# Fourth attention of a four-layer block: high and low halves of K and V a step apart, values laid out with zeros between heads

## What was changed

The pieces of K and V get new steps (`HALVES`). In a step GpSimd now copies the high part before it normalizes, and VectorE makes the low part one step later than GpSimd its high part. V lies in SBUF as 192 columns for each pair of heads: 64 of the first head, 64 zeros, 64 of the second; the zeros are written once, before the attention. The first head's product takes columns 0 to 127 and the second's 64 to 191, and both accumulate into the same 256 columns, of which all 128 rows are useful; ScalarE and VectorE take them with one instruction each for a pair. The low part of K is kept in the memory of K's low weights.

```diff
--- before.py
+++ after.py
@@ -1182,8 +1182,7 @@
 
     BODY = [(4, "nT", 0), (5, "nT", 1), (6, "qT", 0), (8, "qT", 1), (10, "qT", 2), (13, "qT", 3)]
     PRO = NRD = len(BODY)
-    K_AT = {7: 0, 9: 1, 11: 2, 14: 3}
-    V_AT = {2: (0, 2), 3: (0, 3), 10: (1, 0), 12: (1, 1)}
+    HALVES = {3: ("v", 0, 2), 4: ("v", 0, 3), 6: ("k", 1, 0), 8: ("k", 1, 1), 10: ("k", 1, 2), 11: ("v", 1, 0), 13: ("v", 1, 1), 14: ("k", 1, 3)}
 
     with ExitStack() as ctx:
         A = Alloc(nc, ctx, name)
@@ -1199,6 +1198,7 @@
         gb = sb("gb", [P, 2, D])
         gate_sb = sb("gate", [P, 1])
         QT = hl("QT", [P, H, S])
+        V = hl("V", [P, TB, NGR, 3 * dh])
         k_in, v_in = sem("k_in"), sem("v_in")
         kh_done, kl_done, vh_done, vl_done = (sem(n) for n in ("kh_done", "kl_done", "vh_done", "vl_done"))
 
@@ -1240,13 +1240,15 @@
             def pool_work(pool):
                 for y in QT:
                     pool.memset(y[:, :, :].bitcast(F32), 0.0)
+                for y in V:
+                    for t in range(TB):
+                        pool.memset(y[:, t, :, dh:2 * dh].bitcast(F32), 0.0)
 
             load_split(nc, name + "w", (), 1, loads, vector_first, scalar_first, pool_work)
 
         n_sb = sb("n", [P, TB, D])
         nT = hl("nT", [P, KC, S])
-        KT = hl("KT", [P, 8, S])
-        V = hl("V", [P, TB, HD])
+        KT = [sb("KT_hi", [P, 8, S], F32R), w["k"][1][:, :, :].rearrange("p k (c s) -> p (k c) s", s=S)]
         p_sb = [sb(f"p{q}", [P, TB, S]) for q in range(4)]
         nm, rs, ri = (sb(n, [P, 4, TB]) for n in ("nm", "rs", "ri"))
         pT = [[sb(f"pT{h}{q}", [P, KC, S], F32R) for q in range(4)] for h in ("hi", "lo")]
@@ -1266,16 +1268,17 @@
         def done_by(kind, part=0):
             return [r[1:] for r in BODY].index((kind, part)) + 1
 
-        def halves_at(h, last):
-            found = []
-            if h in K_AT and not last:
-                found.append(("k", 1, K_AT[h]))
-            if h in V_AT and not (last and V_AT[h][0]):
-                found.append(("v", *V_AT[h]))
-            return found
-
-        def v_part(part):
-            return part % 2, slice(512 * (part // 2), 512 * (part // 2) + 512)
+        def half_at(h, last):
+            kind, turn, part = HALVES.get(h, ("", 1, 0))
+            return ("", 0, 0) if last and turn else (kind, turn, part)
+
+        def v_of(y, part):
+            t, half = part % 2, part // 2
+            return y[:, t, 4 * half:4 * half + 4, :].rearrange("p g (e d) -> p g e d", d=dh)[:, :, 0:3:2, :]
+
+        def v_raw_of(part):
+            t, half = part % 2, part // 2
+            return v_raw[:, t, 512 * half:512 * half + 512].rearrange("p (g e d) -> p g e d", e=2, d=dh).bitcast(F32)
 
         def x_of(i, b):
             at = TB * (i + b)
@@ -1346,10 +1349,10 @@
                     wait(pe, pl_done, i, lo, H, s + 1)
                     if h % 8 == 0:
                         wait(pe, vl_done, i, lo, 4, 4 * (s // H) + 2 + h // 4)
-                    out = o_ps[g % 2][:, (h % 2) * S:(h % 2 + 1) * S]
+                    e = h % GH
                     for kc in range(KC):
-                        mm = mm3(pe, out, [a[:, kc, (h // 2) * P:(h // 2 + 1) * P] for a in V], [a[s % 4][:, kc, :] for a in pT],
-                                 kc == 0, kc == KC - 1)
+                        mm = mm3(pe, o_ps[g % 2][:, 0:S], [a[:, kc, g, dh * e:dh * e + P] for a in V], [a[s % 4][:, kc, :] for a in pT],
+                                 e == 0 and kc == 0, e == 1 and kc == KC - 1)
                     mm.then_inc(pv_done, 1)
 
                 def project(i, lo, nxt):
@@ -1422,9 +1425,7 @@
                     wait(act, pv_done, i, lo, H, turn * H + (g + 1) * GH)
                     if g == 0:
                         wait(act, out_ready, i, lo, 1, turn)
-                    for e in range(2):
-                        ins = act.activation(OT[0][64 * e:64 * e + 64, g, :], o_ps[g % 2][64 * e:64 * e + 64, e * S:(e + 1) * S], ACT.Copy)
-                    ins.then_inc(oh_done, 1)
+                    act.activation(OT[0][:, g, :], o_ps[g % 2][:, 0:S], ACT.Copy).then_inc(oh_done, 1)
 
                 def round_(i, lo, a, pos, kind, part):
                     bank = r_ps[pos % 2]
@@ -1479,10 +1480,7 @@
 
                 def o_lo(i, lo, turn, g):
                     wait(v, oh_done, i, lo, NGR, turn * NGR + g + 1)
-                    for e in range(2):
-                        r = slice(64 * e, 64 * e + 64)
-                        ins = v.tensor_tensor(OT[1][r, g, :], o_ps[g % 2][r, e * S:(e + 1) * S], OT[0][r, g, :].bitcast(F32), ALU.subtract)
-                    ins.then_inc(ol_done, 1)
+                    v.tensor_tensor(OT[1][:, g, :], o_ps[g % 2][:, 0:S], OT[0][:, g, :].bitcast(F32), ALU.subtract).then_inc(ol_done, 1)
 
                 def residual(i, lo, turn):
                     wait(v, out_ready, i, lo, 1, turn + 1)
@@ -1509,8 +1507,7 @@
 
                 def v_lo(i, lo, turn, part):
                     wait(v, vh_done, i, lo, 4, 4 * turn + part + 1)
-                    t, c = v_part(part)
-                    v.tensor_tensor(V[1][:, t, c], v_raw[:, t, c].bitcast(F32), V[0][:, t, c].bitcast(F32), ALU.subtract).then_inc(vl_done, 1)
+                    v.tensor_tensor(v_of(V[1], part), v_raw_of(part), v_of(V[0], part).bitcast(F32), ALU.subtract).then_inc(vl_done, 1)
 
                 for part in range(4):
                     k_lo(0, 0, 0, part)
@@ -1537,8 +1534,11 @@
                             inverse(i, lo, h + 2)
                         for pos, kind, part in rounds_at(h, last):
                             round_(i, lo, PRO, pos, kind, part)
-                        for kind, turn, part in halves_at(h, last):
-                            (k_lo if kind == "k" else v_lo)(i, lo, turn, part)
+                        kind, turn, part = half_at(h - 1, last)
+                        if kind == "k":
+                            k_lo(i, lo, turn, part)
+                        if kind == "v":
+                            v_lo(i, lo, turn, part)
                         if h == 3 and lo > 0:
                             residual(i, lo, -1)
 
@@ -1587,10 +1587,9 @@
                     pool.tensor_copy(KT[0][:, c, :], k_raw[:, c, :].bitcast(F32)).then_inc(kh_done, 1)
 
                 def v_hi(i, lo, turn, part):
-                    t, c = v_part(part)
                     wait(pool, v_in, i, lo, 16, 16 * (turn + 1))
                     wait(pool, pv_done, i, lo, H, H * turn - H + (16 if part >= 2 else 8))
-                    pool.tensor_copy(V[0][:, t, c], v_raw[:, t, c].bitcast(F32)).then_inc(vh_done, 1)
+                    pool.tensor_copy(v_of(V[0], part), v_raw_of(part)).then_inc(vh_done, 1)
 
                 norm(0, 0, 0)
                 for part in range(4):
@@ -1603,12 +1602,15 @@
                 def body(i, lo, hi):
                     last = hi == B - 1
                     for h in range(H):
+                        kind, turn, part = half_at(h, last)
+                        if kind == "k":
+                            k_hi(i, lo, turn, part)
+                        if kind == "v":
+                            v_hi(i, lo, turn, part)
                         if not (last and h + 2 >= H):
                             normalize(i, lo, h + 2)
                         if h == 0 and not last:
                             norm(i, lo, 1)
-                        for kind, turn, part in halves_at(h, last):
-                            (k_hi if kind == "k" else v_hi)(i, lo, turn, part)
                         if h == 9 and lo > 0:
                             add_bias(i, lo, -1)
```

## The program it belongs to

```python
def _L3_xattn_ref(x, context, ln_gamma, ln_beta, w_q, w_kv, w_out, b_out, gate):
    xn = _layernorm(x, ln_gamma, ln_beta)
    q = (xn @ w_q).reshape(B, SQ, NUM_HEADS, DIM_HEAD)
    kv = context @ w_kv
    k, v = jnp.split(kv, 2, axis=-1)
    k = k.reshape(B, SK, NUM_HEADS, DIM_HEAD)
    v = v.reshape(B, SK, NUM_HEADS, DIM_HEAD)
    scores = jnp.einsum('bqhd,bkhd->bhqk', q * SCALE, k)
    attn = jax.nn.softmax(scores, axis=-1)
    out = jnp.einsum('bhqk,bkhd->bqhd', attn, v).reshape(B, SQ, INNER)
    out = out @ w_out + b_out
    return out * jnp.tanh(gate[0])
...
    x = x + jnp.tanh(g_xattn[3]) * _L3_xattn_ref(_layernorm(x, axis=-1), ctx_1024, ...)
```

## Baseline

| what | before |
|---|---|
| median of 3 runs | 3364.77 us (3358.12 to 3366.07) |
| the profiled execution | 3355.87 us, its span 3354.1 us |
| granted TensorE clock, mean of the execution | 0.878 |
| TensorE matmul busy | 2648.1 us, 79% of the span |
| VectorE busy | 1604.1 us, 48% |
| ScalarE busy | 1274.1 us, 38% |
| GpSimd busy | 1249.8 us, 37% |
| normalization of the weights (`att_p<-att_p,att_ri`), x128 | 132.8 us, 1040 ns each; GpSimd idle before them 296.9 us |

### Its profile

One profiled execution on the slowest core, in us unless ns is written; L12 is line 12 of the kernel. 1 busy time (PEld: TensorE's weight loads), 2 busy tenths in 40 slices (PEclk: granted clock), 3 DMA queues, 4 the chain that ended last, 5 costly groups with the idle time before them and its releaser, 6 DMA issues. The chain is left out here.

```text
span 3354.1 us, 56001 instructions
## 1 busy us (share of the span) xinstructions
PE 2648.1 (79%) x18080; PEld 2408.9 (72%) x18080; DVE 1604.1 (48%) x3706; ACT 1274.1 (38%) x3125; POOL 1249.8 (37%) x1203
## 2 busy tenths in 40 slices
PE   5673497499899999399968899992777777799893
PEld 4563386399888888289967788882777777688882
DVE  3665454566534444455522344334666666342232
ACT  3221143145443333154533344432555555433331
POOL 0012652743217560400046555133444443265313
PEclk9885698599889999699958999996888889799996
DMA  3031353200003341200026333141101010032212
GB/s 109 0 126 45 107 186 106 63 21 21 16 15 120 117 133 40 74 14 21 8 76 225 104 108 115 43 132 68 39 26 35 30 38 1 26 122 96 85 61 88
DMA packets 139056, 239.82 MB, mean 72 GB/s; under 512 B 17680, under 2 KB 89644, under 8 KB 136608
## 3 DMA queue, kind: packets, MB, share of 16 engines
q1 hardware_dynamic: 65536, 134.62, 12.9%
q10 hardware_dynamic: 59424, 64.09, 5.7%
q0 software_dynamic: 13824, 37.53, 3.6%
HBM read 162.35 MB, written 73.79 MB: 70 GB/s over the span
## 5 line engine op out<-in xcount | busy, mean ns | idle before, releaser
L562 ACT ACTIVATE moe_act<-moe_gu 128x256 f32<-128x256 f32 (+1 forms) x431 | 189.6, 440 | 617.6 <-PE moe_gu L95 617.6
L321 POOL TENSOR_TENSOR moe_wlo<-moe_raw,moe_whi 128x768 fp32r<-128x768 f32 (+1 forms) x170 | 340.6, 2004 | 36.6 <-issue 12.9
L853 DVE TENSOR_TENSOR moe_h<-moe_act,moe_gu 128x256 f32<-128x256 f32 x321 | 134.9, 420 | 372.7 <-ACT moe_act L562 355.9
L93 PE MATMUL moe_yp<-moe_whi,moe_hThi 128*128 (+1 forms) x926 | 291.9, 315 | 8.3 <-DVE moe_hTlo L869 8.1
L350 POOL DMA_INDIRECT moe_whi<-rows_y,moe_slot_r x144 | 139.0, 965 | 407.9 <-DMA rows_y<-moe_y 365.2
L93 PE MATMUL moe_gu<-moe_whi,moe_xThi 128*128 (+2 forms) x706 | 282.0, 399 | 0.1
L95 PE MATMUL moe_gu<-moe_whi,moe_xTlo 128*128 (+2 forms) x706 | 265.4, 376 | 0.0
L94 PE MATMUL moe_gu<-moe_wlo,moe_xThi 128*128 (+2 forms) x706 | 264.8, 375 | 0.0
L319 POOL CAST moe_whi<-moe_raw 128x768 fp32r<-128x768 f32 (+1 forms) x170 | 152.4, 896 | 300.8 <-DMA moe_raw<-in_moe_w 300.2
L95 PE MATMUL moe_yp<-moe_whi,moe_hTlo 128*128 (+1 forms) x926 | 261.6, 283 | 0.0
L94 PE MATMUL moe_yp<-moe_wlo,moe_hThi 128*128 (+1 forms) x926 | 261.3, 282 | 0.0
(11 more groups left out here) (491 smaller groups left out, 8157.2 us busy)
## 6 DMA issues: line engine op xcount, KB each, us to landing
moe_raw<-in_moe_w SPq DMA_DIRECT2D x118, 384.0 KB, 3.2
moe_raw<-in_moe_w SPq DMA_DIRECT2D x52, 512.0 KB, 4.5
moe_xr<-rows_x ACTq DMA_DIRECT2D x69, 256.0 KB, 2.8
rows_y<-moe_y ACTq DMA_DIRECT2D x69, 256.0 KB, 2.1
rows_x<-att_zeros SPq DMA_DIRECT2D x16, 512.0 KB, 6.2
kd<-moe_wlo ACTq DMA_DIRECT2D x32, 256.0 KB, 3.6
vd<-moe_wlo ACTq DMA_DIRECT2D x32, 256.0 KB, 3.8
w_wk_hi<-kd SPq DMA_DIRECT2D x8, 1024.0 KB, 4.8
```

The costliest lines, as they stand in the source:

```text
L93: pe.matmul(out, lhs[0], rhs[0], start=first, stop=False, **kw)
L321: pool.tensor_tensor(lo_, cols, hi_.bitcast(F32), ALU.subtract).then_inc(w_done, 1)
L562: act.activation(act_sb[i % 2][:, :], gu[i % 2][:, 0:HC], func).then_inc(act_done, 1)
L853: v.tensor_tensor(h_sb[i % 2][:, :], act_sb[i % 2][:, :], gu[i % 2][:, HC:2 * HC], ALU.mult).then_inc(h_done, 1)
```

## Expected

No engine was full; the order of work, with VectorE waiting for GpSimd's copies, set the pace. From 3365 us, 80 us for the wait and 2 us for the joined reads gave 3283 us, range 3248 to 3318 us.

## Measured

New time over old: 0.9614, so faster.

The kernel after takes 3234.16 us (median of 4 runs, 3229.52 to 3240.58), the kernel before 3365.42 us in the same comparison (3358.12 to 3368.84). The ratio is 0.9614, with a 95% interval of 0.9588 to 0.9640: 131 us faster. The forecast was 3283 us, 82 us faster, with a range that ended at 3248 us.

A forecast was written before the change was run, and what follows sets the result against it.

The forecast's parts named there:

- The wait of VectorE for GpSimd's copies: Fourth attention, before K and V low parts: about 126 us in the loop, of which 80 us come back.
- the cap: Attention loop: TensorE has only 17.3 us without a matmul in 64 us, so 10 us gained each batch.
- The joined output reads: Attention output: joining two reads halves 53.5 us of VectorE and about as much of ScalarE, mostly off path; 2 us.
- whole step of lead: Attention loop: giving GpSimd's copy a step of lead takes VectorE's wait away; 80 us in all.
- The way to the slower side: Attention loop: 60 copies of 0.61 us delay normalization and TensorE, 3402 us; slower by over 0.3% had 0.04.
- What the prediction took as unchanged: TensorE's number of matmuls and columns stays the same; zeros are written while GpSimd has nothing else to do.

## Looking back

### Why the prediction was wrong

The direction and the main mechanism were right, and two terms of the sum were too small. The change gave 131 us where 82 were forecast.

**The wait of VectorE for GpSimd's copies: right in kind, too small in size.** The prediction said that VectorE, which takes its work in order, stood still until GpSimd had normalized and then copied, for about 126 us in the loop, and that 80 us of it would come back. The trace after shows the wait gone (77.0 to 0.0 us before V pieces, 57.2 to 9.3 us before K pieces). With the new schedule alone, V and the output reads left as they were, the kernel took 3261.9 us against 3368.1 us: 106 us, 26 more than the term. This is the main cause of the measured outcome. The wait was indeed not worth its full length, as the prediction said: VectorE's wait for TensorE's scores grew from 16.6 to 43.5 us in the loop, and a kernel that still waited 46.9 us before its V pieces (the old steps with only the copy put ahead of the normalization) took 3246.4 us, no more than the same kernel with the lag too and without that wait (3248.7).

**The step that failed there is the cap.** The prediction argued that TensorE has only 17.3 us without a matmul in 64 us, that part of this serves other waits, and took 10 us for each batch. That treats busy time as work that cannot shrink. It was busy time at a granted clock of 0.89. With the new schedule alone, and nearly as many matmuls (2114 against 2124), a window in the middle of the attention went from 392 to 305 us. TensorE's time without a matmul fell by 47.7 us, some 7.6 us in each of its 6.3 batches, which is inside the 10 us. The other 39.3 us came from its busy time, 302.1 to 262.8 us, at a clock of 1.00. The prediction had put this part at nothing. TensorE's room, too, was larger than its idle time: eight idle matmuls in each step of the kernel before, some 85 us of work in such a window by an estimate, left the time at 1.0003 of what it was and TensorE still without a matmul for 41.7 of 394 us, where it had 89.9 of 392; the clock rose from 0.89 to 0.98. The Trainium skill ("Perfetto Trace Analysis", Identifying the Most-Contended Engine) says that the matmul busy share is not a good measure of how near a kernel is to its limit, since pipelined matmuls look smaller in the trace. The traces agree that the share misleads, but here for another reason: at the low clock the 302.1 us of 392 looked larger than the work was.

**The joined output reads: wrong by more than ten times.** The prediction said that halving 53.5 us of VectorE and as much of ScalarE was "mostly off the path" and counted 2 us. The layout with its reads alone took the kernel from 3368.1 to 3329.2 us, 39 us, and on top of the new schedule it gave 28 us. With VectorE's read alone split again the kernel took 3256.4 us, 22 us more than the 3234.2 of the kernel after; with ScalarE's alone 3239.1 us, which is within the runs' spread. Of the 26.9 us that the second read costs VectorE, then, 22 us (by the medians) to 25 us (by one profiled execution of each) are on the path of the kernel after. The profile before gives a hint why: in the window of 392 us VectorE was busy 250.2 us, 64%, which looks like room; but of the 141.8 us left, 98.5 were its own halt for the copies. Busy or halted in its own order, VectorE filled 89% of the stretch. That it set the pace of the kernel before is argued from this sum and not shown, and the sum overstates it, since some of the halt stood where VectorE later waited for TensorE.

Both misses were needed to leave the range: the sum with 106 us for the schedule, or with 28 us for the reads (what they gave on top of the schedule), gives 3257 us either way, inside it.

**The lag of a step is one of two ways to take the wait away, not the only one.** The prediction gave the credit to the "whole step of lead". With the low part put back into the same step, the copy still first, the kernel took 3249.5 us, 15 us more than with the lag, and the waits were 0.2 us before V and 0.7 us before K. With the lag alone in the kernel before it took 3293.7 us, with waits of 0.2 and 1.1 us. The order alone, on the old steps and with the new layout, took 3246.4 us, where the layout without it took 3329.2. In front of the normalization the copy has no inverse to wait for; behind it, it waits for VectorE's inverse of that same step, and VectorE waits back for the copy.

**The way to the slower side did not come.** The prediction priced it at 3402 us: copies in front of the normalization delay it, and TensorE waits for that. GpSimd had the time: ahead of its normalizations it waited 295.7 us for VectorE's inverses before and still 140.1 us after.

**What the prediction took as unchanged was unchanged.** TensorE's matmuls are the same in number and columns, and writing the zeros took 2 us of GpSimd ahead of a 22 us idle time.

### What to carry to other kernels

Before calling an engine's time off the path, add to its busy time the waits that its own order makes it sit out. If the sum nearly fills the stretch, as it did here for an engine busy 64%, test a shorter or longer instruction on that engine: here 26.9 us of VectorE were worth 22 to 25. Look also at what each wait would meet once it is gone. Do not cap a gain by TensorE's idle time when the granted clock of the stretch is below 1.00; put idle matmuls into the kernel and see what it can hide. When one engine copies and another subtracts, let the copy go ahead of work that waits for the second engine, before thinking of a lag.

### What the runs showed of the hardware

**VectorE's subtractions and GpSimd's operations lengthen each other when both work in SBUF.** In the kernel after, a low part of V on VectorE takes 0.67 us, or 1.43 us when it starts while GpSimd normalizes; a normalization takes 1.04 us, or 1.41 us when it starts behind VectorE's subtraction. GpSimd and VectorE in the kernel after, one timeline each:

```profile
2412.98 0.61 POOL L1592 CAST att_V_hi<-w_wv_hi 128x512 fp32r<-128x512 f32 x1
2413.91 1.04 POOL L1554 TENSOR_TENSOR att_p<-att_p,att_ri 128x512 f32<-128x512 f32 x1 [0.32 <-DVE att_ri L1475]
...
2428.88 1.41 POOL L1554 TENSOR_TENSOR att_p<-att_p,att_ri 128x512 f32<-128x512 f32 x1 [2.15 <-DVE att_ri L1475]
```

```profile
2414.07 1.43 DVE L1510 TENSOR_TENSOR att_V_lo<-w_wv_hi,att_V_hi 128x512 fp32r<-128x512 f32 x1
...
2428.71 0.67 DVE L1506 TENSOR_TENSOR w_wk_lo<-w_wk_hi,att_KT_hi 128x512 fp32r<-128x512 f32 x1
```

The first subtraction starts at 2414.07, GpSimd ends at 2414.95, and the subtraction ends 0.55 us later. The normalization of 2428.88 is longer by 0.37 us, with VectorE's subtraction running to 2429.38. In each pair the one that started first kept its usual time (1.04 and 0.67 us) and the other alone was longer. This fits one of them standing until the other is done, not both running slower. The Trainium skill ("SBUF — State Buffer", SBUF: two separate sides) says that a VectorE operation with two SBUF inputs and a GpSimd operation that reads SBUF take one pair of ports in turn, each for its whole instruction; the trace agrees with the numbers above. In the kernel after such meetings fell on other instructions: the mean of V's low part rose from 692 to 1002 ns, that of the normalization from 1040 to 1166 ns and that of K's copy from 639 to 738 ns, 29 us of engine time, while K's low part fell from 940 to 722 ns, 7 us. They did not keep the gain from coming.

**Reading and writing V in pieces of 64 columns cost nothing.** A high part of V took 639 ns before and 638 ns after, and a low part that meets nobody 0.69 us before and 0.67 us after.

**TensorE's granted clock rose with its work, and alone that did not shorten the kernel before.** It stood at 0.89 with 2124 matmuls in 392 us, at 0.93 with 2494 in 398 us and at 0.98 with 2847 in 394 us, all at the same kernel time, with the extra matmuls in it. The kernel after could not do without the higher clock: its window is 273 us long, and nearly the same matmuls (2067 for 2124) that took 254.0 us in it at 1.00 had taken 302.1 us at 0.89.
